# Layernorm statistics of the incoming rows, spread over more and smaller rounds

### What does this kernel compute?

```python
def _layernorm(x, axis=-1, eps=1e-05):
    m = jnp.mean(x, axis=axis, keepdims=True)
    v = jnp.var(x, axis=axis, keepdims=True)
    return (x - m) / jnp.sqrt(v + eps)
...
x = x + jnp.tanh(g_xattn[0]) * _L0_xattn_ref(_layernorm(x, axis=-1), ctx_1024, ctx_1024, mask, ...)   # 16 heads of 8
x = x + jnp.tanh(g_ffn[0]) * _L0_ffn_ref(_layernorm(x, axis=-1), ...)        # 8 experts, two for each token
x = x + jnp.tanh(g_xattn[1]) * _L1_xattn_ref(_layernorm(x, axis=-1), ...)
x = x + jnp.tanh(g_ffn[1]) * _L1_ffn_ref(_layernorm(x, axis=-1), ...)        # quantised to whole numbers
```

### What does the change do?

The loads of x keep their seven pieces under a name of their own. The statistics are now taken in nine rounds: three as before (tiles 0 to 19), then five of eight tiles and one of four. Round 2 stays in group 0; the others stand in the odd groups 1, 3, 5, 7, 9 and 11, with four tiles after the row maxima of j = 0 and four after those of j = 2. `variances` stays at j = 2, and the first `offsets` at j = 3. `row_stats` waits for the load in which its first tile lies.

```diff
-ROUNDS = [(0, 4), (4, 8), (8, 20), (20, 32), (32, 44), (44, 56), (56, 64)]
+X_LOADS = [(0, 4), (4, 8), (8, 20), (20, 32), (32, 44), (44, 56), (56, 64)]
+ROUNDS = [(0, 4), (4, 8), (8, 20)] + [(n, min(n + 2 * QUAD, TILES)) for n in range(20, TILES, 2 * QUAD)]
...
+def round_of(s):
+
+    n = 2 if s == 0 else 3 + s // 2 if s % 2 else len(ROUNDS)
+    return n if n < len(ROUNDS) else None
...
@@ gpsimd
-                r = 2 + s
-                if j == 2 and there(r, len(ROUNDS)):
+                r = round_of(s)
+                if j == 2 and r:
                     pool.wait_ge(var_ready, r + 1)
                     scale(ROUNDS[r][0] // QUAD)
-                if j == 3 and there(r, len(ROUNDS)):
+                if j == 3 and r:
                     for n in range(ROUNDS[r][0] // QUAD + 1, ROUNDS[r][1] // QUAD):
                         scale(n)
...
@@ vector
-        def row_stats(n, first, end):
-            if first == ROUNDS[n][0]:
-                dve.wait_ge(x_in[n], 16)
+        def row_stats(first, end):
+            for n in range(len(X_LOADS)):
+                if X_LOADS[n][0] <= first < X_LOADS[n][1]:
+                    dve.wait_ge(x_in[n], 16)
             for t in range(first, end):
                 dve.bn_stats(stats[:, t], x_sb[:, t]).then_inc(stats1, 1)
...
-                r = 2 + s
-                if j < 3 and there(r, len(ROUNDS)):
+                r = round_of(s)
+                if r:
                     first, end = ROUNDS[r]
-                    if first + QUAD * j < end:
-                        row_stats(r, first + QUAD * j, first + QUAD * j + QUAD)
-                if j == 2 and there(r, len(ROUNDS)):
-                    variances(r)
-                if j == 3 and there(r, len(ROUNDS)):
-                    offsets(ROUNDS[r][0] // QUAD)
-                if j == 0 and there(r - 1, len(ROUNDS)) and r > 2:
-                    for n in range(ROUNDS[r - 1][0] // QUAD + 1, ROUNDS[r - 1][1] // QUAD):
+                    at = first + QUAD * (j if s == 0 else j // 2)
+                    if j < 3 and at < end and (s == 0 or j != 1):
+                        row_stats(at, at + QUAD)
+                    if j == 2:
+                        variances(r)
+                    if j == 3:
+                        offsets(first // QUAD)
+                r = round_of(s - 1) if s else None
+                if j == 0 and r:
+                    for n in range(ROUNDS[r][0] // QUAD + 1, ROUNDS[r][1] // QUAD):
                         offsets(n)
```

More of the change, by code:

```diff
@@ L171, in layer0_and_experts @@
     ps_h = [ps_s[:, c].rearrange("p t k q -> p (t k q)") for c in range(CHUNKS)]
-    x_in = [sem(f"x_in{n}") for n in range(len(ROUNDS))]
+    x_in = [sem(f"x_in{n}") for n in range(len(X_LOADS))]
     raw_in = [sem(f"r_raw_in{u}") for u in range(2)]
@@ L256, in load_x @@
         def load_x(n):
-            first, end = ROUNDS[n]
+            first, end = X_LOADS[n]
             sp.dma_start(x_sb[:, first:end, :], x_view[:, first:end, :]).then_inc(x_in[n], 16)
@@ L304, in _ @@
         sp.dma_start(bias_rows[EXPERTS * CHUNKS:, :], d["L0_ffn_b_proj"]).then_inc(bias_in, 16)
-        for n in range(3, len(ROUNDS)):
+        for n in range(3, len(X_LOADS)):
             load_x(n)
@@ L1280, in gates @@
             dve.tensor_tensor(rows[:, r, :, 1, DM + 1], rows[:, r, :, 0, DM + 1], ratio[:], ALU.mult).then_inc(gate_set, 1)
-        row_stats(0, *ROUNDS[0])
+        row_stats(*ROUNDS[0])
         variances(0)
@@ L1291, in _ @@
         dve.memset(resets[:], 1.0).then_inc(resets_set, 1)
-        row_stats(1, *ROUNDS[1])
+        row_stats(*ROUNDS[1])
         variances(1)
```

### What did one profiled run look like?

How to read it: one execution, slowest core, us unless ns; L and a number is a source line. 1 busy time by engine, 2 the same in 40 slices (tenths; PEclk the granted TensorE clock), 3 DMA queues, 4 the chain that set the end, 5 groups by cost and what they waited for, 6 DMA issues and landing times. The chain is left out here.

```text
span 858.4 us, 19514 instructions
## 1 busy us (share of the span) xinstructions
PE 701.0 (82%) x6608; PEld 544.0 (63%) x6608; DVE 721.2 (84%) x1821; ACT 595.9 (69%) x1210; POOL 582.0 (68%) x561
## 2 busy tenths in 40 slices
PE   5988879999999989889989989999936879265435
PEld 2767758777777767767768868777723667122135
DVE  3999998989899899686998857778736899799988
ACT  4667657787777765577757757777746878399856
POOL 4675458888888788854677777756558982388810
PEclk9899989999999999799999989999966999656768
DMA  9421912333333122836697768778739622000005
GB/s 242 136 97 63 153 67 90 113 95 118 130 103 125 52 100 104 280 101 201 211 306 242 250 248 269 264 255 275 237 131 299 209 89 78 16 0 1 0 26 171
DMA packets 89665, 127.66 MB, mean 149 GB/s; under 512 B 19888, under 2 KB 64512, under 8 KB 83424
## 3 DMA queue, kind: packets, MB, share of 16 engines
q1 hardware_dynamic: 80016, 108.00, 39.7%
q0 software_dynamic: 8672, 17.99, 6.0%
q10 hardware_dynamic: 880, 0.43, 0.2%
HBM read 82.76 MB, written 43.53 MB: 147 GB/s over the span
## 5 line engine op out<-in xcount | busy, mean ns | idle before, releaser
L531 POOL DMA_INDIRECT m_results<-a_probs,e_to x142 | 147.6, 1040 | 61.5 <-issue 35.2
L521 POOL DMA_INDIRECT m_tokens_to<-r_rows,r_place x128 | 132.8, 1037 | 50.5 <-issue 30.9
L540 POOL TENSOR_TENSOR a_probs<-a_probs,a_top 128x1024 f32<-128x1024 f32 x64 | 122.0, 1907 | 55.2 <-DVE a_top L1512 54.3
L750 ACT ACTIVATE room<-a_ps_s,e_bias 128x512 f32<-128x512 f32 (+1 forms) x160 | 102.2, 647 | 55.3 <-PE a_ps_s L1053 48.9
L658 ACT ACTIVATE a_probs_t<-a_ps_pt 128x512 f32<-128x512 f32 x128 | 69.4, 591 | 65.1 <-PE a_ps_pt L956 65.1
L1542 DVE TENSOR_TENSOR e_hp<-room,e_hp 128x512 fp32r<-128x512 f32 (+1 forms) x160 | 102.8, 642 | 5.5
L1540 DVE CAST e_hp<-room 128x512 fp32r<-128x512 f32 (+1 forms) x160 | 68.1, 425 | 43.4 <-ACT room L750 32.4
L1477 DVE TENSOR_TENSOR a_probs<-a_ps_s,a_mask 128x1024 f32<-128x1024 f32 x64 | 77.8, 1216 | 6.6 <-PE a_ps_s L841 6.1
L940 PEld LDWEIGHTS a_ps_o<-a_vals,a_probs_t 128*64 128x64 f32 x2048 | 66.5, 139 | 21.1 <-issue 20.4
L1512 DVE TENSOR_REDUCE a_top<-a_probs 128x16 f32<-128x1024 f32 x64 | 77.2, 1206 | 0.2
L1049 PE MATMUL a_ps_s<-e_xt,e_weights 128*128 128x512 f32 (+1 forms) x160 | 66.2, 414 | 11.2 <-DMA e_weights<-m_weights_to 10.0
(11 more groups left out here) (366 smaller groups left out, 1937.1 us busy)
## 6 DMA issues: line engine op xcount, KB each, us to landing
e_weights<-m_weights_to SPq DMA_DIRECT2D x40, 1024.0 KB, 5.3
m_weights_to<-r_parts SPq DMA_DIRECT2D x8, 1024.0 KB, 5.5
room<-m_tokens_to SPq DMA_DIRECT2D x31, 264.0 KB, 4.1
c_two<-m_results SPq DMA_DIRECT2D x3, 1536.0 KB, 11.7
a_ctx_in<-in_ctx_dram SPq DMA_DIRECT2D x17, 256.0 KB, 3.7
m_keys_t<-n_keys SPq DMA_DIRECT2D x16, 256.0 KB, 2.2
m_values<-n_values SPq DMA_DIRECT2D x16, 256.0 KB, 3.1
out_dram<-x_sb SPq DMA_DIRECT2D x15, 256.0 KB, 2.3
```

What stands on the lines that cost most here:

```text
L521: pool.indirect_dma_start(tokens_to, bass.IndirectOffsetOnAxis(ap=place[:, k, q:q + 1], axis=0), rows[:, c % RING, q % CT, k, :], None).th ...
L531: pool.indirect_dma_start(results, bass.IndirectOffsetOnAxis(ap=to[:, v, r:r + 1], axis=0), y[:, v, r], None).then_inc(returned[v], 16)
L540: pool.tensor_tensor(probs[:, j], probs[:, j], top[:, j].unsqueeze(2).broadcast_to([P, HEADS, SEQ]), ALU.subtract).then_inc(shifted, 1)
L750: act.activation(h[:, c, at], ps_h[c][:, at], ACT.Gelu_apprx_tanh, bias=bias[:, n % ROWS, c:c + 1]).then_inc(h_sb, 1)
```

### What were the times without the change?

| | before |
|---|---|
| device time, median of 3 (range) | 857.92 us (856.47 to 860.25) |
| profiled execution's own time | 860.07 us |
| its span | 858.4 us |
| TensorE matmul (PE) busy | 701.0 us (82%) |
| VectorE (DVE) busy | 721.2 us (84%) |
| ScalarE (ACT) busy | 595.9 us (69%) |
| GpSimd (POOL) busy | 582.0 us (68%) |
| mean granted TensorE clock, share of full speed | 0.913 |

### What happened to the run time?

New time over old: 1.0055, so slower.

The changed kernel is a little slower: its median is 863.67 us (38 runs, 856.92 to 873.78) beside 858.98 us for the kernel before (38 runs). The ratio is 1.0055, with a 95% interval of 1.0036 to 1.0075, or 4.7 us (3.1 to 6.4). Ratios here leave disturbed runs out, so they can differ a little from the ratio of two medians. The profiled execution took 860.48 us, with a span of 858.7 us, against 860.07 and 858.4 us for the kernel before. So the two profiled executions are almost level at their end, and what the change did is read from the groups of the attention.

What follows compares the result with a forecast made beforehand. The prediction took VectorE to bound the opening groups and TensorE to be full in later odd groups, where VectorE had 2.7 us free. It summed 858 - 6 + 2 = 854 us, with 8 chances in 10 between 850.0 and 858.5.

Steps and rivals of the forecast that it cites:

- VectorE sets the pace in the opening groups: Groups 1 to 4: VectorE busy 20.64 and 20.31 of 21 us around groups 2 and 4, TensorE 18.68 and 15.83.
- The gain on the path: Groups 1 to 4: about 8 us of VectorE work leaves, of which 6 us were counted as gained.
- TensorE's 18.68 busy us: Group 2: of about 3.5 us of VectorE work removed, TensorE's load lets only some 2 us be gained.
- 2.6 us of VectorE work: Group 4: its share of the about 8 us of VectorE work taken from groups 1 to 4.
- A round costs 0.9 us: The seven operations behind a round's bn_stats run from 51.77 to 52.69, 0.9 us; two rounds make 1.8 us.
- just fits the free 2.7 us: Groups 5, 7 and 9 each get 2.6 us of VectorE work, group 11 1.8 us, against 2.7 us free.
- 2 us lost in four groups: Groups 5, 7, 9 and 11: added work between tiles delays TensorE by 0.5 to 0.6 us each, 2 us in all.
- Some of the moved work did fall into these waits: Late odd groups: part of the added work falls into waits for GpSimd's second deviation, up to 1.3 us each.
- the forecast of 0.5 us: Group 11: one of four late groups, each counted as losing 0.5 to 0.6 us.
- The strongest way to the other side: Late groups lengthen in full, 9.6 us; opening gain held to 5 us; end at 862.5 us; no separate chance given.

### Why was the prediction wrong?

The change moved VectorE's rounds of statistics (bn_stats of a few tiles, then seven short operations) from groups 1 to 4 of the first attention, called the opening groups here, to groups 5, 7, 9 and 11, the late ones; a group has four tiles, index j. The kernel was to end at 854 us, 4 us earlier, and it got 4.7 us slower (863.67 us).

The main cause of the outcome: in groups 5, 7 and 9 the moved rounds meet GpSimd's subtraction of the row maxima, and one of their short operations (a tensor_scalar, or one with two SBUF inputs) takes 2.56 us instead of 0.16, waiting for GpSimd. With the seven operations replaced at the same place by bn_aggr, which has one SBUF input, none waited, and the kernel took 853.75 us (ratio 0.9948) where the changed kernel has 1.0055.

Point by point:

- **VectorE sets the pace in the opening groups: right.** Groups 1 to 4 went from 91.6 to 81.2 us, and with the late rounds left out the whole kernel was faster: 852.09 us, ratio 0.9928.
- **The gain on the path, forecast as 6 us: right in kind, too small in the groups.** The trace shows 10.4, while the timed kernel without the late rounds shows 6.2 us (2.5 to 9.8) at its end. Group 2 fell by 3.7 us, from 21.3 to 17.6, where TensorE's 18.68 busy us were to stop it after 2. Group 4 fell from 26.6 to 20.4 us, 6.2 us, where 2.6 us of VectorE work had been counted. The work taken away had been longer than its own length, by waits of the same kind as in the late groups: before the change one tensor_scalar of group 4's round took 1.88 us, the first operation of group 2's round 1.20 us, and the two offset operations near the starts of groups 2, 3 and 4 took 1.38 us together each time. TensorE's clock stood at 0.83 from 110 to 130 us and was at 1.00 over the whole of group 4 afterwards.
- **A round costs 0.9 us: this step failed.** The prediction took the length of the seven operations from group 1, the only round of groups 1 to 4 that no subtraction of GpSimd's met (a memset and short operations ran there). The others could be read in the same trace: 1.20 us for one operation in groups 2 and 3, 1.88 in group 4. In groups 5, 7 and 9 the price was 0.7 us of work and 2.4 us of waiting, 7.2 us over the three groups, and the offset operation at j = 3 took 0.72 us instead of 0.15, 1.7 us more. VectorE's timeline of the kernel before, in group 4, and GpSimd's:

```profile
120.64 0.17 DVE L1185 TENSOR_TENSOR a_var<-stats 128x8 f32<-128x8 f32 x1
120.72 1.88 DVE L1187 TENSOR_SCALAR mean<-mean 128x8 f32<-128x8 f32 x1
```

```profile
120.64 1.94 POOL L540 TENSOR_TENSOR a_probs<-a_probs,a_top 128x1024 f32<-128x1024 f32 x1 [4.84 <-DVE a_top L1512]
```

- **The late work "just fits the free 2.7 us" of VectorE, 2 us lost in four groups: this step failed with it.** Groups 5, 7 and 9 grew by 3.9, 4.3 and 4.3 us, group 11 by 0.4. Group 11 has a shorter round whose operations, at 264.7 to 265.4 us, end before GpSimd's second indirect DMA starts at 265.4; none waits, and there the forecast of 0.5 us was close. The 2.7 us were also too many. They come from a stretch of 21 us, but group 9 itself lasted 18.6 us before the change (209.56 to 228.12), with VectorE busy for 16.59 of them. That leaves 2.0 us, of which 1.28 us are one wait for GpSimd's second deviation:

```profile
216.69 0.16 DVE L1325 SCALAR_TENSOR_TENSOR r_nmr<-r_mv,r_rstd 128x4 f32<-128x4 f32 x1 [1.28 <-POOL r_rstd L496]
```

  Some of the moved work did fall into these waits, as forecast: over groups 5 to 11 they shrank from 5.0 to 2.2 us. With bn_aggr in place of the seven operations the late rounds still cost 5.9 us over groups 5 to 11 (145.8 against 139.9 us), of which 1.9 us lie in groups 6, 8 and 10, where another two-input operation began to wait. How the rest divides isn't shown. The late part of groups 5, 7 and 9 alone, added to the kernel before, made it 2.05% slower.
- **What was not foreseen: TensorE's clock.** The wait leaves TensorE idle for 2.68 us in group 5; behind it the granted clock is 0.63 over 10 us, mostly the level of 1.2 GHz, and 32 short matmuls take 1.90 us instead of 1.11. Group 6 grew from 21.6 to 23.3 us, where group 8 took 20.4 at a clock of 1.00. It didn't come each time: behind the same wait of group 7 the clock stayed at 1.00, and behind that of group 9 it was 0.50 only from 226 to 229 us. In the kernel with scalar_tensor_tensor in place of tensor_scalar it was 0.65 over 230 to 240 us behind that same wait, where the changed kernel had 1.00.
- **The strongest way to the other side, late groups that lengthen in full by the added work (9.6 us) against a gain of 5 us, 862.5 us in all (its terms add up to 862.6): it came closest to the median of 863.67.** It had the right place and part of the cause, but the groups grew by a wait as well as by the work. That its sum came so near is partly luck: the groups gained 10.4 us and lost 13.4, and its two errors, of 5.4 and 3.8 us, go against each other.

Added up in the traces, groups 1 to 11 lost 13.4 - 10.4 = 3.0 us, beside the 4.7 us (3.1 to 6.4) of the timed runs. The remainder isn't assigned: from the start of group 15 on, the profiled executions of all these kernels differ by up to 10.6 us among themselves, and two of them whose added work was one short operation in each of three groups differ by 9.3 us.

The Trainium skill, "SBUF — State Buffer", "Who interferes with whom", states that a DVE instruction with two SBUF inputs contends with a GpSimd instruction that reads SBUF. By the same section of the Trainium skill, tensor_scalar can enter modes that use both port pairs, when its operands meet their conditions, and can then contend too, while a DVE instruction with at most one SBUF input outside those modes does not contend. The runs agree: 2.57 us for a tensor_scalar and for a scalar_tensor_tensor, 2.56 for a tensor_tensor, and no wait for eight bn_aggr. Had the forecast gone by that rule, it would have put each round beside GpSimd's timeline first.

### What carries over to other kernels?

Before short VectorE work is moved, look at what GpSimd does at the new place, and read the moved operations' durations in every place where they stand, not in one. In this kernel a duration of 0.7 to 2.6 us on a few columns was a wait that the profile books as busy time. Where VectorE must work beside GpSimd, try forms with one SBUF input: the same statistics by bn_aggr turned a loss of 0.55% into a gain of 0.52%. And read free time over the group itself: a stretch of 21 us laid over a group of 18.6 us showed 2.7 us free where 2.0 were.

### What did the runs show of the hardware?

In group 7 of the changed kernel VectorE's wait began 0.6 us before the recorded start of GpSimd's subtraction (177.88 against 178.50), while the indirect DMA ahead of it was still on record, and yet not at that DMA's start: two-input operations in its first 0.3 us ran in 0.17 us. The Trainium skill, "Perfetto Trace Analysis", "GPSIMD Engine Instruction", says that GpSimd is eight processors with queues of their own and that the recorded start is the moment at which processor 0 issues its read. That would let the others hold the access earlier; no run here shows it.

Within one execution of the changed kernel TensorE was idle for 2.68 us in each of three groups. The granted clock then was 0.50 from 138 to 147 us behind the first, stayed at 1.00 behind the second, and was 0.50 from 226 to 229 us behind the third. In the kernel whose second four bn_stats stand a tile earlier TensorE was idle for 1.84 us in place of the first, and the clock over 140 to 150 us was 0.65 all the same.
